# Fp16 logits, keys by four tiles, filter weights split in an earlier stage, and a new order of VectorE's searches

## What was changed

- The logits: queries and keys are stored as fp16 parts. `qHL` has the high part of the queries in 64 partitions and the low part in the other 64; `kH` and `kL` hold the two parts of the keys, each twice. A chunk is two fp16 products of 128 rows instead of one float32 product of 64 rows. GpSimd's copy of the queries is gone.
- In a step, TensorE does the neighbours' product in three parts between the logits, then all transposes of a tile, and attends in two halves; ScalarE evacuates all logits of a tile, then all its transposes.
- GpSimd and ScalarE take the factor `bell` later, behind the first sums.
- In the second step VectorE searches a row's largest ahead of the candidates below the threshold.
- `keys` works on four tiles at once, and its moments on three.
- The filters' weights are loaded and split in `gcn`, stored in HBM as fp16 parts, and loaded beside the layer norms ahead of `filters`.

```diff
@@ -231,6 +236,11 @@
                     sp.dma_start(a[:], dram.partition_broadcast(128)).then_inc(sem["affine_loaded"], 16)
                 sp.dma_start(X[:].rearrange("p (t f) -> p t f", t=T),
                              x_kept.rearrange("(t p) f -> p t f", p=128)).then_inc(sem["affine_loaded"], 16)
+                if weights:
+                    parts_in, split, weights_loaded = weights
+                    for n in range(4):
+                        blk = slice(n * KF, n * KF + KF)
+                        sp.dma_start(parts_in[:, blk], split[:, blk]).then_inc(weights_loaded, 16)
 
         @block.vector
         def _(dve):
...
@@ -756,7 +770,23 @@
                 reuse(sp, y_ready, t)
                 sp.dma_start(a8[k][:].bitcast(F16), adjT8[bass.ds(t * 128, 128), :]).then_inc(a8_loaded[k], 16)
 
-            pipelined(sp, [(0, load)])
+            def load_piece(n, _):
+                if n < PIECES:
+                    c, col = n * PIECE // KF, n * PIECE % KF
+                    if n >= RAWS:
+                        sp.wait_ge(w_lo, n - RAWS + 1)
+                    sp.dma_start(raw[n % RAWS][:],
+                                 W2[c * 128:c * 128 + 128, col:col + PIECE]).then_inc(raw_loaded[n % RAWS], 16)
+
+            def store_piece(n, _):
+                if n < PIECES:
+                    sp.wait_ge(w_lo, n + 1)
+                    sp.dma_start(split.rearrange("p (h n) -> p h n", h=2)[:, :, n * PIECE:n * PIECE + PIECE],
+                                 halves[n % RAWS][:].rearrange("p (h n) -> p h n", h=2)).then_inc(w_stored[n % RAWS], 16)
+
+            unrolled(sp, [(0, load), (0, load_piece), (3, store_piece)])
+            for k in range(RAWS):
+                sp.wait_ge(w_stored[k], PIECES // RAWS * 16)
 
...
 
-            pipelined(act, [(1, evacuate)])
+            def high(n, _):
+                if n < PIECES:
+                    if n >= RAWS:
+                        act.wait_ge(w_stored[n % RAWS], n // RAWS * 16)
+                    act.wait_ge(raw_loaded[n % RAWS], n // RAWS * 16 + 16)
+                    act.activation(halves[n % RAWS][:, 0:PIECE], raw[n % RAWS][:], ACT.Copy, scale=SW).then_inc(w_hi, 1)
+
...
 
-            pipelined(dve, [(0, scale), (2, add)])
-
-
-def keys(core, name, src, kT, qT, shape, W1, W2, W3, x_kept=None, pending=None):
+            def low(n, _):
+                if n < PIECES:
+                    dve.wait_ge(w_hi, n + 1)
+                    dve.scalar_tensor_tensor(out=halves[n % RAWS][:, PIECE:], in0=raw[n % RAWS][:], scalar=SW,
+                                             in1=halves[n % RAWS][:, 0:PIECE],
+                                             op0=ALU.mult, op1=ALU.subtract).then_inc(w_lo, 1)
+
+            unrolled(dve, [(0, scale), (2, add), (2, low)])
...
+            def product(n):
+                k, (b, m) = n % 2, CHUNKS[n]
+                w = m * 128
+                pe.wait_ge(xT_ready, n * 2 + 2)
+                pe.wait_ge(q1_done, n)
+                for c in range(2):
+                    last = pe.matmul(q1_bank[0:DA, 0:w], w1[:, c * DA:c * DA + DA], xT[k][:, c * BANK:c * BANK + w],
+                                     start=c == 0, stop=c == 1)
+                last.then_inc(q1_ready, 1)
+                pe.wait_ge(row_done, n)
+                for i in range(m):
+                    for c in range(2):
+                        last = pe.matmul(m_bank[:, i * DA:i * DA + DA], xT[k][:, c * BANK + i * 128:c * BANK + i * 128 + 128],
+                                         wk[:, c * 128:c * 128 + DA], start=c == 0, stop=c == 1)
+                last.then_inc(m_ready, 1)
+                pe.wait_ge(k_lo, n)
+                for c in range(2):
+                    last = pe.matmul(k_bank[:, 0:w], wk[:, c * 128:c * 128 + 128], xT[k][:, c * BANK:c * BANK + w],
+                                     start=c == 0, stop=c == 1)
+                last.then_inc(k_ready, 1)
+
...
-                half = slice(j * DA, j * DA + DA)
-                if n == 0 and j == 0:
-                    pe.wait_ge(q_ready, p + 1)
-                pe.matmul(l_bank[n % 2][:, 0:m], queries[q][half, :], kT[half, c:c + m],
-                          start=True, stop=True).then_inc(l_ready, 1)
-
-            def neighbours(p, j):
+                for part, k in enumerate((kH, kL)):
+                    last = pe.matmul(l_bank[n % 2][:, 0:m], cols(qHL, t, 128), k[:, c:c + m],
+                                     start=part == 0, stop=part == 1)
+                last.then_inc(l_ready, 1)
+
+            def neighbours(p, j, n):
                 t = p * 2 + j
-                moved(pe, a8_loaded, t, j)
-                reuse(pe, u_added, t)
-                core.fence(pe)
                 ps = pvf_bank[j][:, D:]
-                for part, ap in enumerate((hi, lo)):
-                    pe.matmul(ps, core.idh[:], ap(srcF, t), start=part == 0, stop=False)
-                adjacency_times(pe, ps, a8[j], srcF, start=False)
-
-            def attend(p, j):
+                if n == 0:
+                    moved(pe, a8_loaded, t, j)
+                    reuse(pe, u_added, t)
+                    core.fence(pe)
+                    for part, ap in enumerate((hi, lo)):
+                        pe.matmul(ps, core.idh[:], ap(srcF, t), start=part == 0, stop=False)
+                for i in range(T * n // 3, T * (n + 1) // 3):
+                    for part, ap in enumerate((hi, lo)):
+                        pe.matmul(ps, a8[j][:, i * 128:i * 128 + 128], ap(srcF, i), start=False,
+                                  stop=i == T - 1 and part == 1)
+
+            def attend(p, j, n):
                 t = p * 2 + j
-                pe.wait_ge(pT_done, t * NCH + NCH)
-                for i in range(T):
+                pe.wait_ge(pT_done, t * NCH + (NCH // 2 if n == 0 else NCH))
+                for i in range(T * n // 2, T * (n + 1) // 2):
                     last = pe.matmul(pvf_bank[j][:, 0:D], PT[:, i * 128:i * 128 + 128], srcA[:, i * D:i * D + D],
                                      start=i == 0, stop=i == T - 1)
-                last.then_inc(pv_ready, 1)
+                if n == 1:
+                    last.then_inc(pv_ready, 1)
 
             def turn(p, j):
...
+            def half(j, mixed):
+                rows = [(2, lambda p, q, n=n: neighbours(p, j, n)) for n in range(3)]
+                chunks = [(0, lambda p, q, n=n: logits(p, q, j, n)) for n in range(NL)]
+                return [*chunks[0:2], rows[0], *chunks[2:4], rows[1], *chunks[4:], rows[2],
+                        (2, lambda p, q: all_transposes(p, j)), (mixed, lambda p, q: turn(p, 1 - j)),
+                        (2, lambda p, q: attend(p, j, 0)), (mixed, lambda p, q: mix(p, 1 - j)),
+                        (2, lambda p, q: attend(p, j, 1))]
+
+            pipelined(pe, [*half(0, 3), *half(1, 2)], T // 2)
...
             def first_sums(p, q, j):
                 t = p * 2 + j
+                act.wait_ge(guessed, t * 2 + 1)
+                act.activation(first[q][:, j:j + 1], at(chance, q, j), ACT.Exp).then_inc(begun, 1)
+                act.wait_ge(begun, t * 2 + 1)
+                core.fence(act)
+                sums(t, q, j, 0, first)
                 act.wait_ge(guessed, t * 2 + 2)
-                act.activation(first[q][:, j:j + 1], at(chance, q, j), ACT.Exp).then_inc(begun, 1)
                 act.activation(at(bell, q, j), at(bell, q, j), ACT.Exp,
                                scale=0.5 / QUANTILE ** 2).then_inc(begun, 1)
-                act.wait_ge(begun, t * 2 + 2)
-                core.fence(act)
-                sums(t, q, j, 0, first)
 
...
+                                logits_1, turned_1, products_0, exponentials_1, first_1], T // 2)
             else:
-                pipelined(act, [*chunks(0), (3, lambda p, q: products(p, 1)),
-                                (0, lambda p, q: exponentials(p, q, 0)), (1, lambda p, q: second_sums(p, q, 1)),
-                                (0, lambda p, q: first_sums(p, q, 0)),
-                                *chunks(1), (2, lambda p, q: products(p, 0)),
-                                (0, lambda p, q: exponentials(p, q, 1)), (0, lambda p, q: second_sums(p, q, 0)),
-                                (0, lambda p, q: first_sums(p, q, 1))], T // 2)
+                pipelined(act, [logits_0, turned_0, products_1, exponentials_0, second_1, first_0,
+                                logits_1, turned_1, products_0, exponentials_1, second_0, first_1], T // 2)
...
-                pipelined(dve, [take_1, below_0, largest_0, finish_1, sort_0, keep_0,
-                                take_0, below_1, largest_1, finish_0, sort_1, keep_1, check], T // 2)
-
-
-def filters(core, X3, W1, W2, b):
+                pipelined(dve, [take_1, largest_0, below_0, finish_1, sort_0, keep_0,
+                                take_0, largest_1, below_1, finish_0, sort_1, keep_1, check], T // 2)
...
             load_weight(sp, loaded, w1, W1)
```

(142 more changed lines are left out.)

244 lines of the change are left out of this document (85 added, 159 removed).

## What the kernel has to compute

```python
def _top_p_attention(X, W1, W2, W3):
    q = X @ W1.T @ W2.T                       # 64 features
    k = X @ W3.T
    logits = q @ k.T / TAU
    probs = jax.nn.softmax(logits, axis=-1)
    ...
    keep_sorted = cs - sp < TOP_P             # in falling order
    ...
    A = probs * mask
    return A / jnp.maximum(A.sum(-1, keepdims=True), 1e-12)
...
for n in range(STEPS):                        # STEPS = 2
    A = _top_p_attention(Xa, W1, W2, W3)
    Xf = R @ Xf
    Xa = A @ Xa
    Z = Z + Xf @ U1[n].T + Xa @ U2[n].T
...
node = h @ W1                                 # the fourth layer
hw = jnp.einsum('nc,kcf->nkf', h, W2)
x = jnp.einsum('nk,nkf->nf', node, hw)
x = adj @ x
```

## Where the time went without the edit

| | us |
|---|---|
| median of three runs | 3374.41 (3373.42 to 3374.91) |
| profiled execution | 3378.01 |
| its span | 3376.3 |
| TensorE matmul busy | 2512.2 (74%) |
| VectorE busy | 2112.2 (63%) |
| ScalarE busy | 1270.4 (38%) |
| GpSimd busy | 588.6 (17%) |
| mean granted TensorE clock (1.0 is full) | 0.868 |

### One profiled run, no edit

The page is one execution under the profiler, slowest core; times in us unless marked ns, Lnnn a source line. Parts: engine busy times, 40 slices in busy tenths (PEclk is TensorE's granted clock), DMA queues, the critical chain, the costliest instruction groups (busy, mean ns, idle before and its releaser), DMA issues. The chain is left out here.

```text
span 3376.3 us, 47607 instructions
## 1 busy us (share of the span) xinstructions
PE 2512.2 (74%) x14938; PEld 1795.0 (53%) x14938; DVE 2112.2 (63%) x5159; ACT 1270.4 (38%) x2109; POOL 588.6 (17%) x1525
## 2 busy tenths in 40 slices
PE   3488888395749997968754596397748159999999
PEld 2366667384527775757623375275537024444458
DVE  5578887413246667673237777777785767777751
ACT  4455554303256564632245375275532320000000
POOL 0000000000033333320025364264430000000000
PEclk9699999697759998989856797697879579999999
DMA  1222220021000000000100000000000130000013
GB/s 41 105 87 90 92 96 30 25 63 47 15 1 16 20 23 14 17 20 16 39 15 5 5 14 14 5 14 9 9 9 10 37 101 0 0 0 0 0 33 96
DMA packets 44330, 104.10 MB, mean 31 GB/s; under 512 B 5584, under 2 KB 24304, under 8 KB 41328
## 3 DMA queue, kind: packets, MB, share of 16 engines
q1 hardware_dynamic: 44144, 102.05, 9.3%
HBM read 85.46 MB, written 16.58 MB: 30 GB/s over the span
## 5 line engine op out<-in xcount | busy, mean ns | idle before, releaser
L1206 PE MATMUL bank<-kT,step_queries 64*128 64x512 f32 x528 | 285.4, 693 | 315.1 <-ACT step_E L1273 299.8
L1705 DVE SCALAR_TENSOR_TENSOR fil_acc<-bank,fil_node,fil_acc 128x256 f32<-128x256 f32 x682 | 329.9, 484 | 109.9 <-PE bank L1778 97.3
L1206 PEld LDWEIGHTS bank<-kT,step_queries 64*128 64x128 f32 x528 | 107.5, 228 | 491.0 <-ACT step_E L1273 413.2
L1273 ACT ACTIVATE step_E<-bank 128x512 f32<-128x512 f32 (+1 forms) x264 | 137.4, 545 | 412.6 <-PE bank L1206 209.8
L1776 PE MATMUL bank<-fil_wh,fil_xTh 128*128 128x512 f16 x704 | 268.1, 381 | 0.0
L1777 PE MATMUL bank<-fil_wl,fil_xTh 128*128 128x512 f16 x704 | 267.9, 380 | 0.0
L1778 PE MATMUL bank<-fil_wh,fil_xTl 128*128 128x512 f16 x704 | 267.8, 380 | 0.0
L1293 ACT ACTIVATE step_junk<-step_E,step_first 128x2708 fp8e4<-128x2708 f32 x88 | 224.6, 2552 | 14.7 <-ACT step_bell L1300 8.9
L1386 DVE MAX8 step_top<-step_E 128x8 f32<-128x2708 f32 x44 | 131.2, 2982 | 132.9 <-ACT step_E L1273 128.4
L1223 PE MATMUL bank<-H,step_PT 128*128 128x256 f32 x968 | 212.6, 379 | 0.8 <-ACT step_PT L1264 0.8
L1223 PE MATMUL bank<-A,step_PT 128*128 128x256 f32 x968 | 212.6, 379 | 0.7 <-ACT step_PT L1264 0.7
(11 more groups left out here) (339 smaller groups left out, 5433.6 us busy)
## 6 DMA issues: line engine op xcount, KB each, us to landing
gat_A<-in_adj SPq DMA_DIRECT2D x22, 1408.0 KB, 6.1
step_a<-adjT SPq DMA_DIRECT2D x44, 352.0 KB, 3.1
fil_raw<-in_L_W SPq DMA_DIRECT2D x16, 512.0 KB, 4.8
adjT<-gat_a SPq DMA_DIRECT2D x22, 352.0 KB, 2.2
gcn_a<-adjT SPq DMA_DIRECT2D x22, 352.0 KB, 3.0
out_a<-adjT SPq DMA_DIRECT2D x22, 352.0 KB, 2.9
X<-in_x SPq DMA_DIRECT2D x1, 2816.0 KB, 10.9
x_kept<-X SPq DMA_DIRECT2D x1, 2816.0 KB, 9.8
```

The costliest lines, as they stand in the source:

```text
L1206: pe.matmul(l_bank[n % 2][:, 0:m], queries[q][half, :], kT[half, c:c + m], start=True, stop=True).then_inc(l_ready, 1)
L1273: act.activation(E[q][j][:, c:c + m], l_bank[n % 2][:, 0:m], ACT.Copy).then_inc(l_done, 1)
L1705: c(dve.scalar_tensor_tensor(out=acc[k][:], in0=ps, scalar=node[k][:, n:n + 1], in1=acc[k][:], op0=ALU.mult, op1=ALU.add))
```

## A guess before measuring

TensorE was taken to set the pace in the first step and be close to full in the second between repairs. Terms 65 + 40 + 30 + 30 - 15 = 150 us gave 3225 us, between 3155 and 3295.

## Measured

The median fell from 3374.66 us (3373.42 to 3383.48) to 3208.31 us (3207.16 to 3209.8), a ratio of 0.95 with a 95% interval of 0.9485 to 0.9515: 166 us less. The profiled spans are 3376.3 and 3205.4 us, 170.9 us apart, and those are divided up here.

The account below looks back on a forecast made before the run.

Parts of the forecast that it names:

- the term for the second step: Second diffusion step: searching the largest first starts the exponentials earlier and shortens VectorE's threshold wait; 40 us off.
- First step: First diffusion step: fp16 logits take 2.7 us off TensorE for each of 22 tiles, early tiles more; 65 us off.
- Keys: Two keys stages: wide products replace many narrow ones on a nearly full TensorE; 15 us off each, 30 together.
- Filters: Filters: moving the splitting of 16 weight pieces out of the stage ends TensorE's wait; about 30 us off.
- Graph convolution: Graph convolution: each adjacency load issues behind a store awaiting VectorE's split, about 1 us for 16 tiles; 15 us lost.

## Afterwards

### Why the prediction was right in its sum but not in its parts

The time, 3208 us, lies in the range of 3155 to 3295 us, 17 us under the 3225 us forecast, and the direction was right. But the term for the second step was far too large, and three others erred the other way and made up for it: that the sum came out so near is luck.

**The main cause is the fp16 logits.** With float32 logits alone put back the kernel took 3350.5 us instead of 3208.3, so they carry 142 of the 166 us as the changed kernel stands. That is more than they are worth by themselves, for the new search order costs the second step 51.4 us with slow logits and next to nothing with fast ones (both measured with TensorE's old order). With the old orders of TensorE and VectorE around them the fp16 logits bring 91.9 us (3294.6 against 3202.7). Some 34 of these come not from the faster product but from two repairs that the other rounding spares (a repair is a set of further VectorE passes over a pair of tiles where the first cut was not enough). Beside them the two keys stages gave 52.3 us and the filters 27.8; the graph convolution lost 3.6, and the two new orders, TensorE's and that of VectorE's search, together cost 5.7 (3208.3 against 3202.7, 0.2%). The keys, the filters and the graph convolution are read from the stages' times; no run put their edits back.

**First step: 65 us forecast, 82.9 measured.** The forecast took 2.7 us of TensorE's work off each of 22 tiles. The mechanism, less work on the bounding engine, was right: TensorE was busy 47.08 of 50 us before, and a float32 logits instruction took 0.42 us (96 in 40.1 us) where an fp16 product of 512 columns takes 0.2 (96 in 19.38 us, in the filters). The forecast gave all of it to the fp16 logits, and two terms were missing from it. With TensorE's order as before, fp16 took 60.8 us off, part of it one repair of equal values that the other rounding spares (the pair with the repair and the one behind it took 119.3 us in the kernel with float32 logits and the old order, where two ordinary pairs take 104.6, so about 15 us). That leaves some 46 us for the faster products, not 65: an ordinary pair of tiles went from 52.2 to 48.6 us, 1.8 us a tile, as TensorE then waits more (busy 189.8 of 200 us with float32 logits, 182.9 with fp16). TensorE's new order brought another 19.6: without it TensorE stood idle 17 of 200 us, 13.2 of them ahead of the mixing (the product with the weights U1 and U2), waiting for ScalarE's copy. That wait was there before the change too, 10.2 of 200 us. The new order puts half of the attention ahead of the mixing; the wait is gone, and TensorE is busy 193 us of 200.

The Trainium skill's page "FP8 and Floating Point Precision", section "TensorE Precision Notes", says that a true float32 product makes four passes through the array. This trace agrees roughly: two instructions of 0.42 us for a chunk of 512 columns or, the last, 148, where an fp16 product of 512 columns takes about 0.2 us.

**Second step: 40 us forecast, 10.4 measured. This is the step that failed.** The prediction said that searching the largest first starts the exponentials earlier and shortens the wait for the threshold, and took 40 us off although it named the new wait for the logits. The wait for the threshold did go, from 72.7 us to 1.0, but the wait for the logits went from 38.5 to 122.6 us. A pair of tiles without repair took 56.4 us before and 56.7 us after, though TensorE's work in it fell by 8.5 us (windows over such a pair, before and after the change: busy us of PE, PEld, DVE, ACT, POOL, then granted clock, DMA share, GB/s):

```profile
2164.48:2220.89 56.41, 53.90 (x272) 41.53 (x272) 40.56 (x113) 40.99 (x56) 26.39 (x70) 0.90 0.05 14
2148.36:2205.09 56.73, 45.44 (x272) 36.91 (x272) 40.68 (x114) 39.87 (x56) 27.67 (x82) 0.92 0.04 13
```

VectorE's work is the same 41 us in both. TensorE was nearly full there before; after the change no engine is full, and what is left of the pair's time is VectorE's waits for ScalarE and TensorE. And the prediction did not price TensorE's new order in this step at all. The fp16 logits by themselves took 34.4 us off, some 19 of them one repair that they spare (92.4 against 73.1 us for the pair that has it). The new order of TensorE gave 26.5 us of it back, in two places: it puts the neighbours' products between the logits that VectorE is waiting for (122.6 us of waits against 109.4), and half of the attention ahead of the mixing, whose sum VectorE waits for as well (47.5 us against 21.4, with 9.9 us less for the attention itself). With that order put back the second step took 883.4 us instead of 909.9. The search order, from which the forecast expected the gain, made no clear difference with TensorE's old order (1.3 us) and saved 6.8 us with the new one. So the same order that helps the first step by 19.6 us harms the second by 26.5, and the kernel with the old one is 6.6 us faster as a whole (3198.0 to 3203.2 against 3207.2 to 3209.8, 0.2%).

The Trainium skill's page "Perfetto Trace Analysis", section "Optimization Strategy", says that the most-contended engine can change over a kernel's time. The traces agree: in the changed kernel TensorE is busy 499 of the first step's 615 us and VectorE 408, and in the second step VectorE is busy 624 of 910 us and TensorE 514.

**Keys: 30 us forecast, 52.3 measured.** The forecast had wide products in place of many narrow ones on a TensorE that is nearly full. The mechanism fits, and the size was too small: the term was an estimate of 15 us a stage. In the first stage, the products up to the moments took 66.5 us before (822.75 to 889.3 us) and 49.4 after (825.08 to 874.48); the moments with what follows to the first logit took 23.9 and 17.0 us.

**Filters: 30 us forecast, 27.8 measured.** The forecast moved the splitting of the weights' 16 pieces out of the stage. The wait of TensorE for the split pieces is gone: the first product comes 6.8 us behind the first transpose instead of 34.6.

**Graph convolution: 15 us lost by the forecast, 3.6 measured.** The forecast held each adjacency load back by 1 us, 16 times, behind a store. The loads did get slower, 3.9 us to landing by the median instead of 3.0, but a load has the time of a whole product, 4.97 us, to arrive. From 660 to 780 us TensorE waited 2.3 us for them in all. The kernels with parts of the steps put back lost 5 to 6 us in this stage.

### What to carry to other kernels

When an engine's work gets shorter, ask stage by stage who is waiting for it: where it is the limit, fill the gaps that open (another product ahead of one that waits for a copy), and where another engine's loop is the limit, put the work that this engine waits for first and let the filler come behind. Here one order for two stages with different limits gained 19.6 us in one and lost 26.5 in the other. Each stage with its own order would be the next thing to try; no run here did. And changing the order in which an engine waits may only move the waiting: add up its idle time over all lines, not that of the line that was to get better. With the old search order alone put back, the waits for logits and threshold were 47 us shorter and the wait for the mixing 55 us longer.

### What the runs showed that was not expected

- Searching the largest first cost the second step 51.4 us with float32 logits and TensorE's old order, next to nothing (1.3 us) with fp16 logits and that order, and saved 6.8 us with fp16 logits and TensorE's new order. Parts of a change measured one at a time do not add up here.
- Behind a check of the cut in the second step, where VectorE waits for TensorE, TensorE was granted half its clock. At 2206 to 2211 us the granted clock was 0.50 (1.2 GHz), and an fp16 product of 512 columns took 0.63 us from start to end; over both steps the median was 0.38. The low clock followed 9.57 us in which TensorE stood idle.
- Another rounding of the logits spares two repairs of equal values, nine before and seven after, in every kernel with fp16 logits. It is an effect of these data, worth about 15 us in the first step and 19 in the second.
- Half of the attention ahead of the mixing filled TensorE's idle time in the first step, and in the second it made VectorE wait for the mixing: 102.3 us with the old search order, against 21.9 with TensorE's old order.
